# Graph attention and residual norm on eight cores: adjacency cast by DMA into resident fp8 tiles, pairs looked up on chip, edge stage on 32 columns

### Which function is being tuned?

```python
def reference(x, adj, pair_index, Wq, bq, Wk, bk):   # x 2048x512, adj 2048x2048 (mostly 0), pairs 10000x2
    x = layernorm(x + L0(x, adj, pair_index, Wq, bq, Wk, bk))
    return layernorm(x + L1(x, adj, adj))

def L0(x, adj, pairs, Wq, bq, Wk, bk):
    sub, obj = pairs[:, 0], pairs[:, 1]
    q = (x[sub] @ Wq.T + bq).reshape(-1, 8, 64)
    k = (x[obj] @ Wk.T + bk).reshape(-1, 8, 64)
    att = ((q * k).sum(-1) / sqrt(64)).T
    scores = zeros((8, n, n)).at[:, sub, obj].set(att)
    scores = where((1.0 - adj).astype(bool), -inf, scores)   # only existing edges
    scores = scores.at[:, di, di].set(1e-07)
    return (softmax(scores, axis=2).sum(axis=0) / 8) @ x

def L1(x, coef, A):                                  # coef = A = adj
    a = (A + A.T) * 0.5 + eye(n)
    dinv = a.sum(axis=1) ** -0.5
    return (coef @ (dinv[:, None] * a * dinv[None, :])) @ x
```

### What does the change do?

Adjacency tiles are loaded by GpSimd with a transfer that casts to fp8 into 16 resident tiles, up to eight under way; the neighbour search and the column sums read these bytes, and row degrees are counted from found slots. ScalarE's cast is gone. Rows and columns of the neighbour lists come from two arrays, adj and adj_t, the columns by an adding transfer on top of the rows, and ScalarE casts the sum with its accumulator. The pair's indices are looked up by products with one-hot columns, and the edge stage uses 32 columns. The diagonal term is added by VectorE as it saves W, W and u stay float32, and the splits and diagonal matrices are gone. The order of work on every engine is rewritten. The diff, cut to its core:

```diff
-        stage = sb("stage", [P, NS, SW], F32)
-        own8 = sb("own8", [P, OT, N], F8)
-        a8 = sb("a8", [P, 2, N], F8)
-        own_t = sb("own_t", [P, OT, N], F32)
+        a8 = sb("a8", [P, NT, SW], F8)
+        lbuf = sb("lbuf", [P, NL, N], F32)
+        own_t8 = sb("own_t8", [P, OT, N], F8)
+        spent = sb("spent", [P, 1152], F32)
-        w16 = sb("w16", [P, 2, NT, OWN], F16)
+        w_f = sb("w_f", [P, NT, OWN], F32)
...
+        area = a8[:].rearrange("p t n -> p (t n)").bitcast(F32)
+        v_new, v_old = area[0:LM, 0:D], area[0:LM, D:2 * D]
...
+        X_AT = (1, 6, 11, 14)
+        NA = 8
-            def load_tile(J):
-                if J >= NS:
-                    sp.wait_ge(found, J - NS + 1)
-                sp.dma_start(stage[:, J % NS, 0:N], adj2[blk(J), 0, :]).then_inc(a_in[J % NS], 16)
...
+            for c in range(NT // 4):
+                sp.wait_ge(a_in[X_AT[c] % NA], 16 * (X_AT[c] // NA + 1))
+                load_x(c)
...
-            def gather_list(k):
+            def list_index(k):
                 b = k % OT
-                if k >= RS:
-                    pool.wait_ge(rest_idx, 1)
-                    idx = rest_i[:, b:b + 1]
+                if k >= NLIST - OT:
+                    return rest_i[:, b:b + 1]
+                return nbr_u[:, b, k // OT:k // OT + 1]
+
+            def load_tile(J):
+                if J >= NA:
+                    pool.wait_ge(a_in[J % NA], 16 * (J // NA))
+                pool.dma_start(a8[:, J, 0:N], adj[blk(J), :]).then_inc(a_in[J % NA], 16)
+
+            def list_rows(k):
+                if k >= NL:
+                    pool.wait_ge(list_cast, k - NL + 1)
                 else:
-                    pool.wait_ge(found, b + 1)
-                    idx = nbr_u[:, b, k // OT - 1:k // OT]
-                if k < S1:
-                    pool.wait_ge(cleared, 3 + b)
-                else:
-                    pool.wait_ge(summed, LIST_ORDER.index(k - OT) + 1)
-                pool.indirect_dma_start(lbuf[:, b, :], None, adj_both,
-                                        bass.IndirectOffsetOnAxis(ap=u32(idx), axis=0),
-                                        bounds_check=N - 1, oob_is_err=False).then_inc(l_in[k if k < RS else k - S1], 16)
+                    pool.wait_ge(zeroed, 2)
+                pool.wait_ge(found, OT)
+                pool.wait_ge(rest_idx, 1)
+                pool.indirect_dma_start(lbuf[:, k % NL, :], None, adj,
+                                        bass.IndirectOffsetOnAxis(ap=u32(list_index(k)), axis=0),
+                                        bounds_check=N - 1, oob_is_err=False).then_inc(l_in[k], 16)
+
+            def list_columns(k):
+                pool.wait_ge(l_in[k], 16)
+                pool.indirect_dma_start(lbuf[:, k % NL, :], None, adj_t,
+                                        bass.IndirectOffsetOnAxis(ap=u32(list_index(k)), axis=0),
+                                        bounds_check=N - 1, oob_is_err=False, compute_op=ALU.add).then_inc(l_in[k], 16)
 
...
-            def split_w(n):
-                pool.wait_ge(w_saved, n + 1)
-                pool.wait_ge(w_hi, n + 1)
-                dst = w16[:, 1, 2 * n:2 * n + 2, :].rearrange("p t i -> p (t i)")
-                hi = w16[:, 0, 2 * n:2 * n + 2, :].rearrange("p t i -> p (t i)")
-                pool.tensor_tensor(dst, w_f[:, n % 2, :], hi, ALU.subtract).then_inc(w_lo, 1)
-
-            def split_u(g):
-                if g == 0:
-                    pool.wait_ge(summed, LG)
-                for t in range(*NORMS[g]):
-                    pool.wait_ge(u_f32, t + 1)
-                    pool.tensor_tensor(ul[:, t, :], v32[:, t, :], uh[:, t, :], ALU.subtract).then_inc(u_lo, 1)
-
...
+            def own_columns():
+                for b in range(OT):
+                    pool.dma_start(own_t8[:, b, :], adj_t[blk(b), :]).then_inc(own_in, 16)
+
+            def edge_x():
+                pool.wait_ge(idx_set, 1)
+                for n, dst in enumerate((xi, xj)):
+                    pool.indirect_dma_start(dst, None, x_pad,
+                                            bass.IndirectOffsetOnAxis(ap=u32(e_idx[:, n:n + 1]), axis=0),
+                                            ).then_inc(x_edges_in, 16)
+
...
+            for J in range(2, 12):
+                load_tile(J)
+            pool.wait_ge(zeroed, 1)
+            own_columns()
+            load_tile(12)
+            load_tile(13)
+            load_tile(14)
+            load_tile(15)
+            add_first(0)
+            add_first(1)
+            add_first(2)
+            add_first(3)
+            list_rows(0)
+            list_rows(1)
+            list_rows(2)
+            list_rows(3)
+            gather_rest(0)
+            gather_rest(1)
+            gather_rest(2)
+            gather_rest(3)
+            add_second(0)
+            add_first(4)
+            add_second(1)
+            add_second(2)
+            list_columns(0)
+            list_columns(1)
+            list_columns(2)
+            list_columns(3)
+            add_second(3)
+            add_second(4)
+            add_first(5)
+            add_first(6)
+            add_first(7)
+            add_first(8)
+            gather_rest(4)
+            gather_rest(5)
+            list_rows(4)
+            gather_rest(6)
+            gather_rest(7)
+            list_rows(5)
+            gather_rest(8)
+            gather_rest(9)
+            add_second(5)
+            add_second(6)
+            add_second(7)
+            add_second(8)
+            list_columns(4)
+            edge_x()
+            list_columns(5)
+            add_first(9)
+            add_first(10)
+            edge_nbr_x()
+            add_second(9)
+            add_second(10)
+            add_first(11)
+            add_first(12)
+            add_first(13)
+            add_second(11)
+            add_second(12)
+            add_second(13)
+            add_first(14)
+            add_first(15)
+            gather_rest(10)
+            add_second(14)
+            add_second(15)
+            gather_rest(11)
+            gather_rest(12)
+            gather_rest(13)
+            gather_rest(14)
+            gather_rest(15)
 
...
             def own_y(t):
-                pe.wait_ge(w_lo, t // 2 + 1)
-                pe.wait_ge(u_hi, t + 1)
+                if t == 0:
+                    pe.wait_ge(idx_set, 1)
+                pe.wait_ge(w_saved, t // 2 + 1)
+                pe.wait_ge(u_set, t + 1)
                 for b in range(OT):
-                    for k in range(2):
-                        pe.matmul(bank[:, b, :], w16[:, k, t, blk(b)], uh[:, t, :], start=(t == 0 and k == 0), stop=False)
-                pe.wait_ge(u_lo, t + 1)
-                for b in range(OT):
-                    pe.matmul(bank[:, b, :], w16[:, 0, t, blk(b)], ul[:, t, :], start=False, stop=False)
+                    last = pe.matmul(bank[:, b, :], w_f[:, t, blk(b)], v32[:, t, :], start=(t == 0), stop=(t == NT - 1))
+                    if t == NT - 1:
+                        last.then_inc(y_mm, 1)
 
...
+            def look_up():
+                pe.wait_ge(pw_cast, 1)
+                pe.wait_ge(qhot_set, 1)
+                pe.matmul(bank[0:LM, 0, QN:QN + 1], q_hot16[0:QP, :], q16[0:QP, :], start=True, stop=True)
+                for c in range(2):
+                    last = pe.matmul(bank[0:LM, c, 0:QN], q_hot16[0:QP, :], pw16[0:QP, c, :], start=True, stop=True)
+                last.then_inc(look_mm, 1)
+
...
-            def cast_tile(J):
-                act.wait_ge(a_in[J % NS], 16 * (J // NS + 1))
-                dst = own8[:, J, :] if J < OT else a8[:, J % 2, :]
-                if J >= 2 * OT:
-                    act.wait_ge(col_mm, J - 1)
-                act.activation(dst, stage[:, J % NS, 0:N], ACT.Copy, accum_out=row_sum[:, J:J + 1],
-                               saturate=False).then_inc(cast, 1)
-
...
+            def cast_list(k):
+                act.wait_ge(l_in[k], 32)
+                act.activation(s_list[:, OT + k, :], lbuf[:, k % NL, :], ACT.Copy, accum_out=l_sum[:, OT + k:OT + k + 1],
+                               saturate=False).then_inc(list_cast, 1)
...
-            def diag_mats(n):
-                act.wait_ge(dw_set, 1)
-                if n == 0:
-                    act.wait_ge(summed, OWN_SUMMED)
-                    act.wait_ge(at_mm, NT // 2)
-                if n >= 4:
-                    act.wait_ge(w_mm, n - 3)
-                for t in (2 * n, 2 * n + 1):
-                    for k, part in enumerate((DW_HI, DW_LO)):
-                        ins = act.activation(diag_m[:, n % 4, t % 2, k, :], ident[:], ACT.Copy, scale=row(part)[:, t:t + 1])
-                ins.then_inc(diag_out, 1)
-
-            def save_w(n):
-                act.wait_ge(w_mm, n + 1)
-                act.copy(w16[:, 0, 2 * n:2 * n + 2, :].rearrange("p t i -> p (t i)"), bank[:, 6 + n % 2, :]).then_inc(w_hi, 1)
-                if n >= 2:
```

(227 more changed lines are left out.)

810 lines of the change are left out of this document (377 added, 433 removed).

### What did one profiled run look like?

How to read it: one execution, slowest core, us unless ns; L and a number is a source line. 1 busy time by engine, 2 the same in 40 slices (tenths; PEclk the granted TensorE clock), 3 DMA queues, 4 the chain that set the end, 5 groups by cost and what they waited for, 6 DMA issues and landing times.

```text
span 283.1 us, 3077 instructions; the slowest of 8 cores (275.8 to 283.1 us)
## 1 busy us (share of the span) xinstructions
PE 131.0 (46%) x1010; PEld 73.3 (26%) x1010; DVE 175.6 (62%) x470; ACT 117.1 (41%) x182; POOL 139.8 (49%) x108
## 2 busy tenths in 40 slices
PE   0112213223434348366710141949876902999940
PEld 0111001002213123111300111925563702544410
DVE  3499997238469865798970699502955870385250
ACT  1699605438877960000015002940363063027711
POOL 5799920002236878868885460350563686006320
PEclk9999999999999999675555555779998985899995
DMA  7999689999999699996887150330122200000002
GB/s 184 289 314 267 234 265 319 328 330 345 328 325 341 148 234 318 272 217 124 230 245 137 45 94 16 76 56 0 23 45 35 49 2 0 0 0 2 0 5 80
DMA packets 13875, 44.75 MB, mean 158 GB/s; under 512 B 3621, under 2 KB 3621, under 8 KB 11017
## 3 DMA queue, kind: packets, MB, share of 16 engines
q1 hardware_dynamic: 6748, 26.39, 28.2%
q0 software_dynamic: 7104, 18.09, 27.5%
HBM read 52.07 MB, written 0.52 MB: 186 GB/s over the span
## 4 chain that ended last, share of the span: by engine, by line
DVE 26%; DMA 26%; PE 20%; ACT 13%; POOL 7%; issue 5%; SPq 0%; POOLq 0%; ACTq 0%; DVEq 0%
DMA stage<-in_adj 17%; DMA lbuf<-in_adj,nbr_u 6%; DVE nbr_u L1083 5%; PE bank L640 4%; PE bank L703 3%; PE bank L675 3%; POOL lbuf L531 3%; DVE s_list L1139 2%; ACT a L883 2%; DMA e_pair<-in_pairs,e_pid 2%; ACT v L940 2%; POOL v L467 2%; PE bank L771 2%; PE bank L678 2%; DVE w L1221 2%
## 5 line engine op out<-in xcount | busy, mean ns | idle before, releaser
L467 POOL DMA_INDIRECT v<-in_x,nbr_u x32 | 54.1, 1690 | 53.0 <-issue 36.1
L1083 DVE FIND_INDEX8 nbr_u<-eights,stage 128x8 uint32<-128x2056 f32 x16 | 36.7, 2294 | 0.0
L531 POOL TENSOR_TENSOR lbuf<-v,own_t 128x512 f16<-128x512 f32 x16 | 18.4, 1157 | 25.1 <-ACT v L934 25.1
L883 ACT ACTIVATE a<-stage 128x2048 fp8e4<-128x2048 f32 x14 | 26.8, 1911 | 8.2 <-DMA stage<-in_adj 8.2
L486 POOL DMA_INDIRECT gbuf<-in_x,rest_i x16 | 16.7, 1041 | 26.9 <-PE bank L640 23.5
L640 PE MATMUL bank<-gbuf,spread 128*128 128x512 f32 x32 | 22.1, 784 | 1.6 <-DVE v L1183 1.6
L599 PE MATMUL bank<-ones_h,a 128*128 128x1 f16 x224 | 8.1, 166 | 29.0 <-ACT a L883 29.0
L658 PE MATMUL bank<-r_list,s_list 128*128 128x128 f16 x256 | 21.5, 239 | 0.0
L1082 DVE TENSOR_TENSOR stage<-stage,off_diag 128x128 f32<-128x128 f32 x16 | 5.2, 324 | 25.9 <-ACT a L883 19.7
L918 ACT ACTIVATE rows<-rows 128x4 f32<-128x4 f32 x4 | 0.8, 206 | 49.0 <-DVE rows L1227 49.0
L888 ACT ACTIVATE sgn<-bank,half_p 128x500 fp8e4<-128x500 f32 x20 | 12.5, 674 | 19.3 <-PE bank L609 19.3
(11 more groups left out here) (318 smaller groups left out, 352.6 us busy)
## 6 DMA issues: line engine op xcount, KB each, us to landing
stage<-in_adj SPq DMA_DIRECT2D x16, 1024.0 KB, 14.6
v<-in_x SPq DMA_DIRECT2D x8, 512.0 KB, 20.2
own_t<-in_adj SPq DMA_DIRECT2D x2, 1024.0 KB, 21.9
stage<-in_wq_t SPq DMA_DIRECT2D x1, 1024.0 KB, 7.8
stage<-in_wk_t SPq DMA_DIRECT2D x1, 1024.0 KB, 21.8
v<-in_x,nbr_u POOLq DMA_INDIRECT x32, 9.3
out_dram<-x_own SPq DMA_DIRECT2D x2, 256.0 KB, 2.7
gbuf<-in_x,rest_i POOLq DMA_INDIRECT x16, 6.5
```

Source lines behind the costliest of these rows:

```text
L467: pool.indirect_dma_start(v32[:, t, :], None, x_pad, bass.IndirectOffsetOnAxis(ap=u32(nbr_u[:, t, s:s + 1]), axis=0), bounds_check=N - 1, ...
L531: pool.tensor_tensor(ul[:, t, :], v32[:, t, :], uh[:, t, :], ALU.subtract).then_inc(u_lo, 1)
L883: act.activation(dst, stage[:, J % NS, 0:N], ACT.Copy, accum_out=row_sum[:, J:J + 1], saturate=False).then_inc(cast, 1)
L1083: dve.max_index(nbr_u[:, J, :], eights[:, 0, :], stage[:, J % NS, :]).then_inc(found, 1)
```

### How long did it take before?

| what | us |
|---|---|
| median of 3 runs | 282.7 (282.16 to 287.26) |
| profiled execution, span of its slowest core | 283.1 |
| DVE busy | 175.6 |
| POOL busy | 139.8 |
| PE busy | 131.0 |
| ACT busy | 117.1 |
| transfers | 44.75 MB, mean 158 GB/s |

### What happened to the run time?

Run time went down by 8.6%.

The kernel takes 258.9 us at the median of 4 runs (258.8 to 260.5) against 283.4 us before: 0.914 of the time, with a 95% interval of 0.910 to 0.919. It is 24 us faster, and the forecast was 57.

What follows compares the result with a forecast made beforehand. The prediction took transfers to bound the kernel up to 121 us, then the pair chain and the work behind the list weights. List weights at 143 us plus 84 us gave about 227; it predicted 226 us, range 203 to 252.

Steps and rivals of the forecast that it cites:

- The load stage: Adjacency tile loads: no tile waits for a free buffer any longer; last tile searched near 80 us, 20 us sooner.
- Pair search some 35 us sooner: After the tile loads: the pair search is no longer held behind the list sums; some 35 us sooner in all.
- The fetch saves most of 6.0 us: Pair fetch after the pair search: the on-chip lookup saves most of its 6.0 us.
- List weights near 143 us: List weights ready near 143 us instead of 174, as 12 MB of list rows and 48 x gathers still pass through GpSimd.
- 84 of 109 us behind the list weights: From the list weights to the kernel's end: 25 us taken off 109 us, leaving 84 us.
- the diagonal matrices, the second halves and the splits: Work behind the list weights that goes away; POOL L531 alone 18.4 us, products 11 us in 16 tiles; 25 us taken off.
- The slower way, casting loads under the rate of plain ones: Slow casting loads, or GpSimd's issue and serial order, push last x rows past 240 us; end near 290 us; slower chance 0.04.
- 143 + 84: Whole kernel: list weights near 143 us plus 84 us behind them, about 227 us.

### Why was the prediction right in direction and wrong in size?

The main cause of the 24 us is that the indices of the pairs that are edges are known 31 us sooner, at 127.6 us instead of 159.0: by a pair search that no longer stops for the list sums, and by a lookup on chip in place of a fetch. With one wait added on VectorE that delays them to 151.5 us, the changed kernel takes 275.2 us instead of 258.9, so about 16 of the 24 us go. GpSimd comes to the gathers of the edge rows at 133 to 134 us and then waits 17.9 us for the indices, and the chain of that run leads through this wait and the gathers of x behind it to a row sum ahead of the W products, which begin at 192.1 us instead of 178.3. With a shorter delay, to 147.5 us, GpSimd waits 10.3 us, the W products begin at 188.7 us and 9 to 11 us are lost. The loss follows the wait of GpSimd.

That price holds in the changed kernel's order of work. This order has 11 of the 16 row sums and the projections of the edge stage ahead of the W products, where the old one had 6 row sums and no projections, and the early indices let it do so without beginning the W products later. In the old order GpSimd waited only 6.4 us for the indices. No run has the new order alone, or early indices in the old order, so how the 16 us divide between the two stays open. The rest, some 8 us, is about what the new tail gives: with float32 W and u alone the kernel before gained 4 us (280.0 us), and with the diagonal matrices gone too it took 276.5 us in one run against 284.2.

Point by point:

- **The load stage.** I expected the last tile searched near 80 us, 20 sooner. It was searched at 77.0 us, against 98.9 before, so this step held. But of these 22 us only 4 reached the pair search, which began at 102.3 us instead of 105.9.
- **Pair search some 35 us sooner.** It ended at 117.2 us instead of 134.3, 17 sooner. It could have been sooner still: TensorE's first row sums stood ahead of the product that the search needs, and their gather landed at 95 us, 45 us after its issue. Yet with the search 15 us earlier the kernel took 262.2 us, so that wait cost nothing here; GpSimd comes to the edge gathers at 133 us anyway. That the search ended sooner comes from its no longer stopping: with a stop put back until four lists are cast it ended at 137 us.
- **The fetch saves most of 6.0 us.** This term was mis-sized. I priced the transfer alone. From TensorE's product of the pair numbers to the indices it was 18.5 us before (140.5 to 159.0) and is 5.2 us now. Of the 18.5 us, 10 were GpSimd's order: the numbers were cast at 141.8 us, and GpSimd came to the fetch at 152.1, behind gathers of x. Meanwhile TensorE and VectorE stood for 17.8 and 10.6 us, since their order of work had the row sums behind this chain. In a run that issued the fetch 6 us sooner it took 10.4 us instead of 6.0 and landed only 2 us sooner.
- **List weights near 143 us.** This is the step that failed. They were ready at 175 us, against 174 before, 32 us later than forecast. I had subtracted the gains of the first stages from the list weights, as if these hung on the same chain. They hung on the gathers of lists, and the last two of these stood late in GpSimd's order: rows issued at 115 and 119 us, columns at 131 and 136 us, so that the last list was cast at 151 us. Then came VectorE's order, which puts three more row additions, the own sums and the edge scores between lists and weights. With weights and W products moved ahead of the last row sums, the weights were ready at 159.3 us. So 16 of the 32 us are this order. Of the rest, some 9 us are that the lists themselves were cast only at 151 to 152 us, and 7 us the work from the cast lists to the weights. At the end of the kernel the order was worth less than 16 us: that kernel took 252.9 us, 6 us less, or 10 less than a kernel timed beside it (262.6 us) that differs from the changed one only by an exchange of two calls on ScalarE.
- **84 of 109 us behind the list weights.** It took 82 us, but that the size held is luck, for its terms did not. I booked 25 us to the diagonal matrices, the second halves and the splits. All of these gone together gave the kernel before 8 us, in one run. The term that was mis-sized is the product itself: I took two float32 products of 784 ns in place of six float16 ones of 379 ns and booked a gain of 11 us. But a float32 product stands in two records (32 for 16 row sums), and the mean durations overlap. Measured in the chain at the full clock, a tile of Y takes 1.72 us in float32 and 1.29 us in float16, a loss of 7 us over 16 tiles. What made up for it is work that had left this stretch: from 176 us on 6 row sums were left instead of 10, and the projections of the edge stage (8.8 us) were done. TensorE's idle time there fell from 21.5 to 3.5 us; 11.9 us of the 21.5 had been a wait for the splits.
- **The slower way, casting loads under the rate of plain ones.** It did not come. The 16 tiles, 16 MB of float32, and the first three 1 MB loads of x had landed when the last search started, at 74.7 us. The Trainium skill, "DMA: Bandwidth & Descriptors", section "SWDGE vs HWDGE vs iDMA", says that a transfer that casts or accumulates must be issued by GpSimd. The trace agrees as far as it goes: all 16 casting loads stand on POOL, at 570 ns of issue each, and the first gathers of x, issued behind them at 36 us, landed at 75.6 us; GpSimd waited 22.4 us for them. The last gather of x was issued at 183 us, far from the 240 us of this rival.

In the sum, 143 + 84 was forecast and 175 + 82 came: the miss stands in the first term, and the second came out by terms that cancel.

### What carries over to other kernels?

A gain in an early stage is not to be subtracted from every later mark. Follow each mark's own inputs: here the pair chain came 31 us sooner and the list weights not at all, and much of the gain showed up as work moved out of a stretch in which TensorE is nearly full. A small fetch in the middle of a chain costs the time from request to answer: here 18.5 us, of which 10 were the issuing engine's earlier work and 6 the transfer. Price it by the timeline of the engines that issue and wait, not by the transfer's own time. When you price a product from a row, count its records against the calls in the program. And when a later stage shrinks as forecast, check whether it shrank for the forecast reason: put one part alone on the old kernel.

### What did the runs show of the hardware that I had not expected?

VectorE's search for eight positions in 2056 columns takes the same 2294 ns on bytes as on float32. A tile of Y takes TensorE 1.72 us as two float32 products and 1.29 us as six float16 products, both at a granted clock of 1.00.

TensorE ran at the lower of its two clock levels (granted clock 0.50, which is 1.2 GHz) from 120 to 140 us in the changed kernel, with 12.5 of 20 us busy, after a stretch from 60 to 100 us in which it was busy only 8 of 40 us. The four windows show it: length in us, busy us and instructions of TensorE, its weight loads, VectorE, ScalarE and GpSimd, then the granted clock, the share of the DMA engines and GB/s:

```profile
60.00:80.00 20.00, 3.43 (x99) 2.93 (x96) 14.96 (x30) 3.90 (x7) 3.18 (x2) 1.00 1.05 192
80.00:100.00 20.00, 4.53 (x44) 2.64 (x45) 2.75 (x23) 4.06 (x6) 10.87 (x7) 1.00 1.04 310
100.00:120.00 20.00, 15.96 (x42) 4.81 (x40) 18.04 (x61) 6.01 (x6) 14.04 (x12) 0.91 1.03 210
120.00:140.00 20.00, 12.54 (x53) 5.00 (x52) 15.01 (x68) 2.21 (x3) 15.34 (x12) 0.50 0.77 187
```

The kernel before had that level from 140 to 180 us, where the changed one had 0.65 and 0.69, and in the stretch from the first W product on the clock was 0.89 before and 0.95 after. So the clock differs between the two kernels; what it is worth in the 24 us was not measured.
